# Layer 1's exponentials behind the transposes, denominators from TensorE, and a new order of work

**Trace summary.** One profiled execution on the slowest core, in us unless ns is written; L12 is line 12 of the kernel. 1 busy time (PEld: TensorE's weight loads), 2 busy tenths in 40 slices (PEclk: granted clock), 3 DMA queues, 4 the chain that ended last, 5 costly groups with the idle time before them and its releaser, 6 DMA issues. The chain is left out here.

```text
span 165.9 us, 3348 instructions; the slowest of 8 cores (160.7 to 165.9 us)
## 1 busy us (share of the span) xinstructions
PE 147.8 (89%) x1141; PEld 120.4 (73%) x1141; DVE 123.8 (75%) x349; ACT 70.7 (43%) x214; POOL 72.2 (44%) x82
## 2 busy tenths in 40 slices
PE   7899989589999999899999996998689979798970
PEld 5688867467888778899899975885469756575750
DVE  0569476599899747799798199569542899999983
ACT  3135141089599952323023201240022589799600
POOL 1243650697423646280450076056594224554311
PEclk9999999987999999999999999999689999999999
DMA  5988669993783120535558306713000000000002
GB/s 150 251 252 220 176 96 225 347 268 115 149 327 130 47 83 0 138 121 193 187 140 253 119 0 183 258 65 126 0 4 0 0 0 6 2 0 4 0 33 93
DMA packets 7199, 19.75 MB, mean 119 GB/s; under 512 B 784, under 2 KB 1552, under 8 KB 7184
## 3 DMA queue, kind: packets, MB, share of 16 engines
q1 hardware_dynamic: 7184, 19.55, 39.8%
HBM read 19.02 MB, written 0.52 MB: 118 GB/s over the span
## 5 line engine op out<-in xcount | busy, mean ns | idle before, releaser
L566 ACT ACTIVATE pr<-pr,nmax 128x256 f32<-128x256 f32 (+1 forms) x64 | 28.3, 447 | 11.4 <-DVE nmax L755 11.4
L755 DVE CUSTOM_DVE_ANT_0 pr<-bank,madd 128x128 f32<-128x128 f32 (+1 forms) x96 | 25.6, 329 | 1.3 <-PE bank L1136 0.7
L601 ACT ACTIVATE pr<-bank,columns_sb 128x256 f32<-128x256 f32 x16 | 7.6, 477 | 30.5 <-PE bank L321 29.5
L1136 PE MATMUL bank<-columns_sb,pr 128*128 128x128 f32 x128 | 17.0, 276 | 0.9 <-ACT pr L572 0.8
L1136 PEld LDWEIGHTS bank<-columns_sb,pr 128*128 128x128 f32 x128 | 14.2, 141 | 4.3 <-issue 1.4
L469 POOL TENSOR_TENSOR pr<-pr,nmax 128x512 f32<-128x512 f32 x8 | 8.3, 1040 | 14.5 <-DVE nmax L755 14.4
L873 DVE CAST KThi<-pr 128x256 fp32r<-128x256 f32 x16 | 7.1, 446 | 7.4 <-PE bank L321 7.4
L289 POOL TENSOR_SCALAR ring0hi<-raw 128x1024 fp32r<-128x1024 f32 (+1 forms) x6 | 6.4, 1069 | 13.4 <-DMA raw<-units 6.9
L566 ACT ACTIVATION_READ_ACCUMULATOR pr<-pr,nmax 128x1 f32 x64 | 12.2, 191 | 0.0
L289 POOL TENSOR_SCALAR ring1hi<-raw 128x1024 fp32r<-128x1024 f32 (+1 forms) x6 | 6.9, 1152 | 11.3 <-PE bank L321 7.8
L578 ACT ACTIVATE pT<-bank 128x512 f32<-128x512 f32 x19 | 10.9, 595 | 1.5 <-PE bank L1136 1.3
(11 more groups left out here) (216 smaller groups left out, 458.7 us busy)
## 6 DMA issues: line engine op xcount, KB each, us to landing
raw<-units SPq DMA_DIRECT2D x24, 512.0 KB, 4.2
raw<-pieces SPq DMA_DIRECT2D x8, 384.0 KB, 5.2
x_rows_sb<-x_rows SPq DMA_DIRECT2D x1, 512.0 KB, 12.8
bo_all<-rows SPq DMA_DIRECT2D x2, 256.0 KB, 8.9
raw<-units SPq DMA_DIRECT2D x2, 256.0 KB, 9.8
out<-nrm SPq DMA_DIRECT2D x2, 256.0 KB, 2.0
bv_all<-rows SPq DMA_DIRECT2D x1, 256.0 KB, 10.3
w_all<-rows SPq DMA_DIRECT2D x1, 256.0 KB, 10.6
```

What stands on the lines that cost most here:

```text
L566: last = nc.scalar.activation(part, part, ACT.Exp, bias=nmax[t][:, j * blocks + i:j * blocks + i + 1], scale=-1.0, accum_out=den[t][:, at: ...
L601: nc.scalar.activation(g[f % GS], bank(("up", f))[:, 0:N], ACT.Gelu_apprx_tanh, bias=column(B1 + f))\
L755: last = nc.vector.tensor_tensor_reduce(pr[t][:, j, cols], bank(("S", n, j))[:, cols], madd[:, e, :], -scale, FAR, ALU.add, ALU.min, nmax[ ...
L1136: mm = nc.tensor.transpose(bank(("P", n, j))[:, i * P:(i + 1) * P], pr[n % 2][:, j, i * P:(i + 1) * P], ident)
```

**Starting point.**

| | before |
|---|---|
| median of 3 runs | 171.12 us (170.3 to 171.43) |
| profiled execution, span of its slowest core | 165.9 us (cores 160.7 to 165.9 us) |
| TensorE busy | 147.8 us (89%) |
| VectorE busy | 123.8 us (75%) |
| ScalarE busy | 70.7 us (43%) |
| GpSimd busy | 72.2 us (44%) |
| DMA | 19.75 MB, mean 119 GB/s |

**Computes.**

```python
# layer 0
h = jnp.concatenate([ctx, x], axis=1)
q = x @ q_w + q_b; kv = h @ kv_w + kv_b
attn = softmax(where(mask, q @ k.T / 32, -inf))
a = (attn @ v) @ out_w + out_b + x
y = gelu(rmsnorm(a) @ w1 + b1) @ w2 + b2 + x
# layer 1, with q of 32 heads, k and v of 8
q = y @ Wq + bq; k = ctx @ Wk + bk; v = ctx @ Wv + bv
attn = softmax(q @ k.T / 4 + add_mask)
o = (attn @ v) @ Wo + bo + y
out = (o - mean(o)) * rsqrt(var(o) + eps) * gamma + beta
```

**Change tried.** The program is written anew with its steps in another order on every engine. In layer 1:

- Steps 4, 5 and 6 transpose the shifted scores before the exponential is taken, and ScalarE takes the exponential out of PSUM into the transposed tile (`exp_turned`), in place of a copy. Step 7 keeps the old way; two of its four banks are shifted.
- The sums of all four steps come from TensorE, as products of ones with the transposed probabilities (`denominators`); ScalarE copies them out and GpSimd raises them to the power of -1 (`invert`).
- Queries are computed by entry, with rows on partitions, and then transposed (`query1`, `turn("qT", ...)`), and interleaved with the end of the MLP.
- The matmuls of `stay_awake`, whose results are not used, are gone.
- The second entry's output is taken in two banks and stored in two halves.

In layer 0 and the MLP: keys come before queries; each of the first four loads holds context, `x` and key weights; rows of biases are loaded from 128 copies in HBM; keys and values of layer 1 are computed within layer 0's attention, the values with columns on partitions and then transposed; high parts of weights and of the MLP's middle are shared by GpSimd, ScalarE and VectorE, and rests by VectorE and GpSimd; 12 slots hold middle parts where there were 4, 8 tiles each hold probabilities and transposed ones, and four MLP weights have rooms outside the ring.

```diff
-SHIFTED = [(4, 1), (4, 3), (5, 1), (5, 3), (6, 1), (6, 3), (7, 1), (7, 3)]
...
+SHIFTED = [(4, 0), (4, 1), (4, 2), (4, 3), (5, 0), (5, 1), (5, 2), (5, 3), (6, 0), (6, 1), (6, 2), (6, 3), (7, 1), (7, 3)]
...
+SUMMED_BY_PE = [4, 5, 6, 7]
+EXPED_TURNED = [4, 5, 6]
...
+                def invert(n):
+                    old = before(INV_OF, n)
+                    if old is not None:
+                        wait_drained(pool, ("AV", old))
+                    wait_drained(pool, ("D", n))
+                    count("inverted", n)
+                    pool.tensor_tensor(inv[INV_OF[n]][:, :], wide[WIDE_OF[n]][:, :], minus_one[:, :].broadcast_to([P, RC * R]),
+                                       ALU.pow).then_inc(inverted, 1)
...
+                def exp_turned(n, j):
+                    old = before(PT_OF, (n, j))
+                    if old is not None:
+                        wait_attended(act, old[0])
+                    wait_full(act, ("P", n, j))
+                    act.activation(pT[:, PT_OF[(n, j)], :], bank(("P", n, j))[:, :], ACT.Exp, scale=-1.0).then_inc(emptied(("P", n, j)), 1)
...
+                def denominators(n):
+                    old = before(WIDE_OF, n)
+                    if old is not None:
+                        wait_wide_free(act, old)
+                    wait_full(act, ("D", n))
+                    act.activation(wide[WIDE_OF[n]][:, :], bank(("D", n))[:, 0:RC * R], ACT.Copy).then_inc(emptied(("D", n)), 1)
...
+                def middle_hi(f):
+                    old = before(GS_OF, f)
+                    if old is not None:
+                        for e in range(E):
+                            wait_step(act, ("down", old, e))
+                    wait_drained(act, ("up", f))
+                    count("act_rounded", ("g", f))
+                    act.activation(gs[GS_OF[f]][0], g[G_OF[f]], ACT.Copy).then_inc(act_rounded, 1)
...
+                    if n in SUMMED_BY_PE:
+                        dve.wait_ge(inverted, place("inverted", n))
+                    else:
+                        wait_drained(dve, ("I", n))
...
+                def query_rows(e):
+                    dve.wait_ge(bq1_loaded, 16)
+                    wait_full(dve, ("Q1", e))
+                    dve.scalar_tensor_tensor(q_rows[:, e, :], bq1_row[:, :], float(DH1) ** -0.5, bank(("Q1", e))[:, :],
+                                             ALU.mult, ALU.add).then_inc(emptied(("Q1", e)), 1)
...
-                def query1(c):
-                    u = Q1_UNIT + c // 2
-                    if c == 0:
-                        ahead_of_rest("Q1", 0, u, lambda h, k: hT[h][:, k, N:2 * N], "yT")
-                        return
-                    wait_split(u)
-                    wait_free(("Q1", c))
-                    w = by_columns(u)
-                    product(bank(("Q1", c))[:, 0:N], lambda h, k: w[h][:, k, c % 2 * P:(c % 2 + 1) * P],
-                            lambda h, k: hT[h][:, k, N:2 * N], every).then_inc(filled(("Q1", c)), 1)
...
+                    if n in EXPED_TURNED:
+                        pe.wait_ge(columns_loaded, 16)
+                        pe.wait_ge(shifted, place("shifted", (n, j)))
+                    else:
+                        pe.wait_ge(exped, place("exped", (n, j)))
...
-                def stay_awake(name, count):
-
-                    wait_free(name)
-                    for _ in range(count):
-                        nc.tensor.matmul(bank(name)[:, :], hT[0][:, 0, 0:P], hT[0][:, 0:2, 0:N])
...
+                def denominators(n):
+                    pe.wait_ge(zeroed, 10)
+                    wait_free(("D", n))
+                    for j in range(SB):
+                        wait_drained(pe, ("P", n, j))
+                    for a in range(2):
+                        for j in range(SB):
+                            part = pT[:, PT_OF[(n, j)], :].rearrange("p (c a q) -> p a c q", a=2, q=R)[:, a]
+                            ones = ones0[:, :] if layer(n) == 0 else ones1[:, a, :]
+                            mm = pe.matmul(bank(("D", n))[32 * j:32 * (j + 1), 0:RC * R], ones, part, start=a == 0, stop=a == 1)
+                    mm.then_inc(filled(("D", n)), 1)
...
-                def value1(e):
-                    if e == 0:
-                        wait_split(V1_UNIT)
-                        wait_free(("V1",))
-                    w = by_columns(V1_UNIT)
-                    mm = product(bank(("V1",))[:, e * KW1:(e + 1) * KW1], lambda h, k: hT[h][:, k, rows_of(e)],
-                                 lambda h, k: w[h][:, k, :], every)
-                    if e == E - 1:
-                        mm.then_inc(filled(("V1",)), 1)
+                def context_product(name, first):
+                    wait_rest(pe, "w", "KV1")
+                    wait_free((name,))
+                    w = by_columns("KV1")
+                    for k in every:
+                        wait_rest(pe, "x", k)
+                        for a, b in PASSES:
+                            mm = pe.matmul(bank((name,))[:, 0:N], w[a][:, k, first:first + KW1], hT[b][:, k, 0:N],
+                                           start=k == 0 and (a, b) == PASSES[0], stop=k == KC - 1 and (a, b) == PASSES[-1])
+                    mm.then_inc(filled((name,)), 1)
...
+                def query1(e, q):
+                    if q == 0:
+                        wait_free(("Q1", e))
+                        wait_rounded(pe, "yT", e)
+                    else:
+                        wait_drained(pe, ("yT", e))
+                    for a, b in (PASSES[:1], PASSES[1:])[q]:
+                        for k in every:
+                            u = ("Qa", "Qb")[k // 2]
+                            if b == 0:
+                                wait_rounded(pe, "w", u)
+                            else:
+                                wait_rest(pe, "w", u)
+                            mm = pe.matmul(bank(("Q1", e))[:, :], hT[a][:, k, N + e * R:N + (e + 1) * R], by_rows(u)[b][:, k % 2, :],
+                                           start=(a, b, k) == (0, 0, 0), stop=(a, b, k) == (*PASSES[-1], KC - 1))
+                    if q == 1:
+                        mm.then_inc(filled(("Q1", e)), 1)
...
+                down(15, 1)
+                down(13, 1)
+                turn("yT", 0, y[:, 0, :], ("A", 0))
+                down(3, 1)
+                down(2, 1)
+                query1(0, 0)
+                query1(0, 1)
+                residual_rows("OP1", 0)
+                turn("qT", 0, q_rows[:, 0, :], ("Q1", 0))
+                down(12, 1)
+                down(10, 1)
+                down(9, 1)
                 scores(4)
-                query1(3)
-                residual("OP1", 1, resid1)
-                stay_awake(('P', 4, 0), 2)
+                down(11, 1)
+                down(8, 1)
+                turn("yT", 1, y[:, 1, :], ("A", 1))
+                probs(4, 1)
+                query1(1, 0)
+                scores(5)
+                query1(1, 1)
                 probs(4, 0)
-                stay_awake(('S', 5, 0), 2)
-                scores(5)
-                probs(4, 1)
+                probs(4, 3)
+                probs(5, 0)
+                residual_rows("OP1", 1)
+                probs(5, 2)
+                turn("qT", 1, q_rows[:, 1, :], ("Q1", 1))
+                probs(5, 1)
+                scores(6)
                 probs(4, 2)
-                probs(4, 3)
-                stay_awake(('P', 5, 0), 4)
-                probs(5, 0)
+                probs(5, 3)
+                denominators(4)
                 attend(4)
-                scores(6)
-                probs(5, 1)
-                stay_awake(('I', 4), 2)
-                inverse(4)
-                probs(5, 2)
-                probs(5, 3)
-                stay_awake(('S', 7, 0), 2)
-                scores(7)
-                attend(5)
-                output("OP1", 0, O1_UNIT, 0, 4)
+                denominators(5)
                 probs(6, 0)
                 probs(6, 1)
+                attend(5)
+                scores(7)
+                output("OP1", 0, 0)
+                output("OP1", 0, 1, PASSES[:1])
+                probs(6, 3)
                 probs(6, 2)
-                probs(6, 3)
-                inverse(5)
-                stay_awake(('AV', 6), 3)
+                output("OP1", 0, 1, PASSES[1:])
+                probs(7, 2)
                 attend(6)
+                denominators(6)
                 probs(7, 0)
-                inverse(6)
                 probs(7, 1)
-                probs(7, 2)
                 probs(7, 3)
-                output("OP1", 0, O1_UNIT, 1, 5)
-                inverse(7)
+                denominators(7)
                 attend(7)
-                output("OP1", 1, O1_UNIT, 0, 6)
-                output("OP1", 1, O1_UNIT, 1, 7)
+                output("OP1", 1, 0)
+                output("OP1", 1, 1, PASSES[:1])
+                output("OP1", 1, 1, PASSES[1:])
```

(331 more changed lines are left out.)

1658 lines of the change are left out of this document (806 added, 852 removed), and 64 rows, old and new, of tables (FILLS, FREED_BY, ORDER, PR_OF).

**After the run.** The kernel now needs 94.4% more time.

The kernel after takes 333.51 us, the one before 171.12 us (medians of five executions each): 162.4 us slower, where 10.4 us faster was forecast. Over the three executions of the kernel after that took 331.3 to 333.5 us the ratio is 1.9437, with a 95% interval of 1.9318 to 1.9555; the other two took 341.9 and 343.0 us.

The account below looks back on a forecast made before the run. TensorE was taken as near its limit through layer 0 and the MLP, VectorE as fuller in layer 1's attention. Gains of 4.4, 4.0 and 2.0 us sum to 10.4 us, from 171.1 to 160.7 us; range 154 to 169 us.

Parts of the forecast that it names:

- the strongest way to end slower: GpSimd's four powers of 256 columns, guessed 4 us each, 16 us on the path: 176.7 us; slower by over 1%: 0.13.
- VectorE's work that leaves layer 1: Layer 1's attention: sums (5.3 us) and four evictions (2.7 us) leave VectorE, 3.6 us comes; net 4.4 us gained.
- The three late rests of weights: Rests of three late weight units coming to VectorE in layer 1, 1,181 ns each, some 3.6 us added.
- Masks that begin under the MLP's last down products: Layer 1's entry 0 masks start under entry 1's last down products, filling 4.0 of VectorE's 6.1 us idle, 120-130 us.
- the MLP's stalls: TensorE idle 2.4 us between 105 and 120 us; rounding half the gelu results on ScalarE gives back 2.0 us.
- The front reordered: The kernel's front, reordered with the same bytes and products, was counted as 0.
- a clock that may fall without the unused matmuls: Matmuls with no useful output go; nothing counted for them or for a clock that may fall without them.

**Why the prediction was wrong.**

**The main cause of the outcome.** GpSimd's power of -1 costs about 159 ns for each column of 128 rows. Four of 256 columns took 41.2 us each, 165.0 us in all, and nearly every microsecond was on the path: VectorE, which multiplies by the inverses, waited 162.2 us for them. With the power taken of half the columns each took 20.7 us and the kernel 252.1 us instead of 333.5 us. With reciprocals on VectorE in place of the powers the kernel took 185.5 us, and with the inverses left out 182.8 us.

**The step that failed: the price of the power.** The prediction named this operation as the strongest way to end slower, priced it at 4 us each by a guess, and so had 176.7 us where 333.5 us came. The row at hand said 570 ns for one column. A multiply-and-add on one column on that engine took 190 ns, so the power had some 380 ns more in it for one column, and nothing showed that this was paid once and not by the column. Measured: 590 ns for 1 column, 2.9 us for 16, 20.7 us for 128, 41.1 us for 256. From the rows alone the bounds were 0.6 us (all of it paid once) and 380 ns times 256 or 97 us (all of it paid by the column), and 4 us was near the low end of them. The central forecast of 160.7 us itself put the power at nothing.

The Trainium skill, GPSIMD Engine Reference, "Elementwise — side-by-side cycle accounting", has 4,497 ns for an addition of 2,048 columns, 2.2 ns each. This case's trace agrees for plain arithmetic, 1,039 ns for a subtraction of 512 columns or 2.0 ns each, and the power is some 78 times that.

**VectorE's work that leaves layer 1, 4.4 us counted as gained on the path: near in size, not in effect.** Between the first mask of layer 1 and the end VectorE was busy 31.05 us before. With the power replaced by reciprocals on VectorE it was 32.7 us, 7.0 us of them the reciprocals, so the rest fell by some 5.4 us. (The three late rests of weights that were counted into layer 1 started at 117.4, 120.0 and 125.1 us, ahead of its first mask at 126.4 us.) The end did not come sooner by as much. From the start of the last addition of `x` behind the MLP, which completes layer 1's input, to the end it was 44.1 us before and 42.2 us with the reciprocals (medians of the cores whose clock held). Without any inverse those cores' spans were another 3.0 us shorter (166.8 against 169.8 us, on another chip). A bank now goes mask, GpSimd's subtraction, transpose, exponential, product in one line, where half of the banks went straight from mask to exponential:

```profile
POOL pr L625 <- DVE nmax L987: 14.1, 9, 7.4
ACT pT L745 <- PE bank L1415: 8.8, 6, 4.3
```

These two rows are from the waits of the kernel with reciprocals between 120 and 171 us (total, times, longest): ScalarE's exponentials waited 8.8 us for TensorE's transposes, and GpSimd's subtractions 14.1 us for VectorE, but those had waited 14.4 us before too. Whether the longer line cost anything was not isolated.

**Masks that begin under the MLP's last down products, 4.0 us counted, and the MLP's stalls, 2.0 us counted: the first mask came sooner, the end did not.** TensorE was busy 14.78 of 15 us between 105 and 120 us, where it was busy 12.64 us. From the first product of the MLP to the first mask of layer 1 it was 58.9 us before and 52.8 us after (medians of eight cores), 6.1 us sooner. But an early mask pays only if the rest follows. Down products and queries of the second entry now lie behind it, and from it to the end TensorE was busy 28.0 us before and 32.0 us with the reciprocals.

**The front reordered, counted at no cost: wrong, and the largest miss behind the power.** The keys and values of layer 1, which filled TensorE's wait for the norm between layer 0 and the MLP, were moved forward, and the wait stayed open. With the power replaced by reciprocals, TensorE's windows there are

```profile
60.00:75.00 15.00, 8.85 (x61) 5.97 (x60) 12.16 (x15) 6.75 (x12) 9.73 (x8) 0.81 0.49 137
75.00:90.00 15.00, 15.00 (x103) 14.65 (x103) 7.12 (x15) 7.26 (x14) 0.00 (x0) 0.85 0.35 110
```

and before the change they were

```profile
60.00:75.00 15.00, 14.35 (x132) 13.06 (x131) 11.27 (x18) 4.78 (x11) 9.01 (x10) 1.00 0.24 73
75.00:90.00 15.00, 15.00 (x103) 13.76 (x103) 13.79 (x21) 2.90 (x7) 4.44 (x4) 1.00 0.62 185
```

TensorE is busy 8.85 us instead of 14.35 us (first number after the length), and its granted clock (the number ahead of the last two) is 0.81 and 0.85 where it was 1.00. These are means over a dip: on another core of that execution the clock was 0.66, 0.70 and 0.62 in the three 5 us from 65 to 80 us and 1.00 again from 80 us. The first product of the MLP started at 72.0 to 73.8 us on the eight cores after and at 65.7 to 70.6 us before, medians 73.2 and 67.5 us: 5.7 us lost, which took back nearly all of the 6.1 us above, so that the first mask of layer 1 came at 126.1 us after and 126.5 us before. That the moved work is the reason is read from the windows; no run moved it back. It is more than the 3.5 us by which the cores whose clock held stayed longer with no inverse at all (166.8 against 163.3 us).

**Nothing counted for a clock that may fall without the unused matmuls: a term was missing, and its cause is open.** On the cores where it held, the clock was 1.00 from 125 to 160 us without them. But with the power out, most cores (24 of 32 with no inverse at all) had a mean clock of 0.80 to 0.83, on one looked at closely from 15 us on, and were some 13 us longer (180.3 against 166.8 us, medians). This is the size of the 13.2 us by which that kernel stayed above the one before, and no term of the sum had it. What brought it on is open: the kernel with the powers runs the same program up to layer 1's attention, and in its profiled execution all eight cores had a clock of 1.00 up to 60 us. The Trainium skill, TensorE: Matmul & The Clock Gate, "Seeing it yourself", tells of a limiter of current that holds a whole die at 13/16 of the clock, which is 0.8125. The 0.81 of the windows agrees with that level. That a whole die is held is not what these runs show, and the measurement decides: in one execution of the kernel with reciprocals cores 0 and 1 had a mean clock of 0.963 and cores 2 and 3 of the same die 0.82.

**What to carry to other kernels.**

An operation whose only row is one column wide has no price at 256 columns: take the span from "paid once" to "paid by the column", and if its upper end would be the longest item on the path, keep it off the path or measure it alone first. Reciprocals belong on the smallest tile that holds the distinct sums: 16 columns on VectorE took 250 ns, 256 columns 1.74 us, and on GpSimd by power 2.9 and 41.1 us. Work moved forward out of a gap can leave the gap open: here TensorE was busy 8.85 instead of 14.35 us of the 15 around it, and its clock fell to 0.62 to 0.70 there. Read starts of stages over all cores: on the slowest core of each kernel the MLP started 3.3 us later, by the medians of eight cores 5.7 us.

**What the runs showed of the hardware.**

GpSimd's power of fp32 is linear in columns over 1, 16, 128 and 256 (590, 2,907, 20,738 and 41,138 ns), in two kernels and with other engines idle or busy. Its 159 ns per column of 128 rows stand beside 2.0 ns for a subtraction on the same engine and 6.8 ns (1,744 / 256) for a reciprocal on VectorE. Also unexpected: kernels with as much TensorE work as before (147.6 us busy beside 147.8 us), and the power out, had cores at a mean granted clock of 0.80 to 0.83 in each of ten executions, often beside cores of the same die above 0.95, while the kernel before, on the same chip in the same sets, had none under 0.95 in fourteen. The kernel with the powers, with the same program up to layer 1's attention, had 1.00 up to 60 us on all eight cores of its profiled execution.
